# A graph network with routed FFN: tap-pair sums held behind the five-tap split, first moments in halves, low part last

### Which function is being tuned?

```python
# B=8 graphs, N=1024 nodes, D=128 features; adj is 8 x 1024 x 1024
x = x + gnn(layernorm(x), adj)
x = x + ffn(layernorm(x))
# gnn, xn = layernorm(x):
h = relu(bn1(conv1d(xn, 1 tap)))                 # pointwise
x_conv = relu(bn2(conv1d(h, 17 taps, pad 8)) + xn)
s = xn @ w_se.T + b_se                           # 3 numbers per node
A = exp(-|s_i - s_j|^2) * adj
x_nmp = A @ relu(xn @ w_msg.T + b_msg)
gnn = GRU(input=[x_conv, x_nmp], state=xn)
# ffn: the 511 nodes of largest xn2 @ wr + br get gelu(xn2 @ w1 + b1) @ w2 + b2,
# times that weight; then + xn2 for all nodes
```

### What does the change do?

Three things are changed, for the first graph only, except that the order of the three matmuls of the pointwise convolution is changed for all graphs. GpSimd's sums of tap pairs, and with them everything behind them in its program, wait until VectorE has written the low part of the five shared taps (`W_SC`). VectorE takes the statistics of the first graph in two halves of four tiles: it waits for the first half of x, makes its moments, mean and variance, then the second; GpSimd takes each half's power -0.5 as its variance is there. In the pointwise convolution TensorE takes the two matmuls that read the high part of the features first, and waits for their low part only ahead of the third.

```diff
             def inv_std0():
-                pool.wait_ge(agg, 1)
                 for h, done in ((0, rstd0_ok), (1, rstd_ok)):
+                    pool.wait_ge(agg, h + 1)
                     ts = slice(h * TH, (h + 1) * TH)
                     nc.gpsimd.tensor_tensor(rstd[:, ts], ve[:, ts], col(V_EXP, TH), ALU.pow).then_inc(done, 1)
@@ GpSimd
                 differences(b, 0)
                 if first:
+                    pool.wait_ge(wL_ok, W_SC + 1)
                     pairs_of_taps()
                 differences_of_e(b)
@@ VectorE
+            def moments1_of(b, ts):
+                for t in ts:
+                    nc.vector.bn_stats(st[:, 0, t, :], xall[:, b % NX, t, :]).then_inc(stats1, 1)
...
+            def moments0(h):
+
+                dve.wait_ge((x0_in, x_in[0])[h], 16)
+                moments1_of(0, range(h * TH, (h + 1) * TH))
+                mean_and_variance(0, stats1, (h + 1) * TH, slice(h * TH, (h + 1) * TH), h)
...
-            def mean_and_variance(k, stats, n):
+            def mean_and_variance(k, stats, n, ts, turn):
...
-            moments1(0)
-            mean_and_variance(0, stats1, T)
+            moments0(0)
+            moments0(1)
             normalise0()
@@ TensorE
                 for h in range(NH):
+                    w, hs = weight(W_C1), half(h)
+                    wait(pe, xTH_ok, b, NH, h + 1)
+                    MM(Db[h][:, :], w(0), xTH[:, q, hs], start=True, stop=False)
+                    MM(Db[h][:, :], w(1), xTH[:, q, hs], start=False, stop=False)
                     wait(pe, xTL_ok, b, NH, h + 1)
-                    three(Db[h][:, :], weight(W_C1), xTH[:, q, half(h)], xTL[:, q, half(h)],
-                          True, True).then_inc(c1_ps, 1)
+                    MM(Db[h][:, :], w(0), xTL[:, q, hs], start=False, stop=True).then_inc(c1_ps, 1)
```

More of the change, by code:

```diff
@@ L535, in inv_std2 @@
             def inv_std2():
-                pool.wait_ge(agg, 2)
+                pool.wait_ge(agg, NH + 1)
                 nc.gpsimd.tensor_tensor(rstd2[:, B - 1, :], ve[:, :], col(V_EXP, T), ALU.pow).then_inc(rstd2_ok, 1)
@@ L928, in moments1 @@
                     dve.wait_ge(rstd_ok, b)
[L929 to L934, removed]
+                dve.wait_ge(x_in[b % 2], 16 * (b // 2 + 1))
+                moments1_of(b, range(T))
+            def moments0(h):
+                dve.wait_ge((x0_in, x_in[0])[h], 16)
+                moments1_of(0, range(h * TH, (h + 1) * TH))
+                mean_and_variance(0, stats1, (h + 1) * TH, slice(h * TH, (h + 1) * TH), h)
             def moments2(b):
@@ L940, in moments2 @@
                     nc.vector.bn_stats(st[:, 1, t, :], xall[:, b % NX, t, :]).then_inc(stats2, 1)
-            def mean_and_variance(k, stats, n):
-                (me, mo), (ve_, vo) = ((st[:, k, :, i], st[:, k, :, i + 3]) for i in (1, 2))
+            def mean_and_variance(k, stats, n, ts, turn):
+                (me, mo), (ve_, vo) = ((st[:, k, ts, i], st[:, k, ts, i + 3]) for i in (1, 2))
                 dve.wait_ge(stats, n)
[L946 to L954, removed]
+                TT(msum[:, ts], me, mo, ALU.add)
+                TT(mdif[:, ts], me, mo, ALU.subtract)
+                TS(vsum[:, ts], ve_, 1.0 / D, EPS, ALU.mult, ALU.add).then_inc(mom1, 1)
+                dve.wait_ge(mom1, turn + 1)
+                TS(mean[:, ts], msum[:, ts], 0.5, None, ALU.mult)
+                STT(mdif[:, ts], mdif[:, ts], 0.25, mdif[:, ts], ALU.mult, ALU.mult)
+                STT(vsum[:, ts], vo, 1.0 / D, vsum[:, ts], ALU.mult, ALU.add).then_inc(mom2, 1)
+                dve.wait_ge(mom2, turn + 1)
+                TT(ve[:, ts], vsum[:, ts], mdif[:, ts], ALU.add).then_inc(agg, 1)
             def normalise0():
@@ L1323, in ffn_step @@
                     moments2(B - 1)
-                    mean_and_variance(1, stats2, T * B)
+                    mean_and_variance(1, stats2, T * B, slice(0, T), NH)
                 elif not last:
```

### Where does the old version spend its time?

One profiled execution on the slowest core, in us unless ns is written; L12 is line 12 of the kernel. 1 busy time (PEld: TensorE's weight loads), 2 busy tenths in 40 slices (PEclk: granted clock), 3 DMA queues, 4 the chain that ended last, 5 costly groups with the idle time before them and its releaser, 6 DMA issues.

```text
span 562.3 us, 9026 instructions
## 1 busy us (share of the span) xinstructions
PE 545.6 (97%) x2964; PEld 416.6 (74%) x2964; DVE 475.0 (84%) x1048; ACT 354.9 (63%) x616; POOL 275.7 (49%) x346
## 2 busy tenths in 40 slices
PE   7799999999999999999999999999999999899996
PEld 3786798678966896689767986798678966666663
DVE  6987478679898989899898989899979987978722
ACT  4856475856686577747674857575856673555552
POOL 2740354325358344834484546654545365536552
PEclk9999999999999999999999999999999999899999
DMA  8602700180008300650047001800171006402111
GB/s 274 278 2 76 300 0 2 45 308 23 2 0 270 142 2 1 193 220 1 1 124 289 1 2 52 323 2 1 46 283 46 1 1 191 148 16 81 36 36 61
DMA packets 33339, 54.52 MB, mean 97 GB/s; under 512 B 2098, under 2 KB 23051, under 8 KB 33166
## 3 DMA queue, kind: packets, MB, share of 16 engines
q1 hardware_dynamic: 29710, 48.42, 24.7%
q0 software_dynamic: 3584, 5.54, 2.8%
HBM read 44.21 MB, written 13.43 MB: 103 GB/s over the span
## 4 chain that ended last, share of the span: by engine, by line
PE 86%; DVE 8%; ACT 3%; DMA 2%; issue 1%; SPq 0%; DVEq 0%; ACTq 0%
PE N L1504 20%; PE M L1481 10%; PE C L1355 7%; PE C L1357 7%; PE C L1356 7%; PE D L1475 5%; PE N L1609 5%; PE N L1355 4%; PE N L1356 3%; PE N L1357 3%; ACT hab L674 2%; DVE tr L1014 2%; PE M L1356 2%; PE M L1355 2%; PE M L1357 2%; PE D L1355 2%
## 5 line engine op out<-in xcount | busy, mean ns | idle before, releaser
L780 ACT ACTIVATE tr<-D 128x512 f32<-128x512 f32 x128 | 76.4, 597 | 76.9 <-PE D L1475 75.2
L1481 PEld LDWEIGHTS M<-cst,adjb 128*128 128x128 f32 x512 | 63.9, 141 | 35.2 <-issue 21.2
L1475 PE MATMUL D<-V,U 128*128 128x512 f32 x128 | 89.3, 698 | 0.0
L1481 PE MATMUL M<-cst,adjb 128*128 128x128 f32 x512 | 76.8, 273 | 0.6 <-DVE ga L1101 0.6
L578 POOL DMA_INDIRECT sel<-R,ridx x56 | 61.1, 1090 | 16.0 <-issue 14.0
L1504 PE MATMUL N<-ga,msgF 128*128 128x512 f32 x128 | 64.2, 594 | 0.0
L1504 PE MATMUL N<-tz,msgF 128*128 128x512 f32 x128 | 64.2, 594 | 0.0
L1355 PE MATMUL C<-zR,wc 128*128 128x256 f32 x208 | 60.6, 291 | 0.6 <-DVE zR L1023 0.6
L1356 PE MATMUL C<-zR,wc 128*128 128x256 f32 x208 | 58.7, 282 | 0.0
L1357 PE MATMUL C<-zR,wc 128*128 128x256 f32 x208 | 58.6, 282 | 0.0
L1131 DVE TENSOR_SCALAR_CACHE_REDUCE junk<-W,R 128x1024 bf16<-128x1024 f32 (+3 forms) x64 | 51.7, 808 | 3.9 <-ACT W L742 3.9
(11 more groups left out here) (236 smaller groups left out, 1527.6 us busy)
## 6 DMA issues: line engine op xcount, KB each, us to landing
adjb<-in_adj SPq DMA_DIRECT2D x8, 4096.0 KB, 14.9
adjb<-sel SPq DMA_DIRECT2D x7, 516.0 KB, 5.3
xall<-in_x SPq DMA_DIRECT2D x7, 512.0 KB, 5.2
out<-R SPq DMA_DIRECT2D x7, 512.0 KB, 3.5
R<-in_conv_w SPq DMA_DIRECT2D x1, 1088.0 KB, 8.6
sel<-R,ridx POOLq DMA_INDIRECT x56
xall<-in_weights SPq DMA_DIRECT2D x1, 832.0 KB, 11.0
xall<-in_x SPq DMA_DIRECT2D x2, 256.0 KB, 2.9
```

The costliest lines, as they stand in the source:

```text
L780: nc.scalar.activation(E[:, u % NE, :], Db[u % NH][:, :], ACT.Exp, scale=-1.0).then_inc(exp_ok, 1)
L1475: MM(Db[h][:, :], U[:, t * P:(t + 1) * P], V[:, half(h)], start=True, stop=True).then_inc(d_ps, 1)
L1481: i = TR(Mb[h][:, k * P:(k + 1) * P], adjb[:, h * TH + k, t * P:(t + 1) * P], ident)
```

### How long did it take before?

| what | value |
|---|---|
| time, median of 3 runs | 564.93 us (564.66 to 565.52) |
| profiled execution: its own time, its span | 564.87 us, 562.3 us |
| TensorE matmul busy | 545.6 us (97%) |
| VectorE busy | 475.0 us (84%) |
| ScalarE busy | 354.9 us (63%) |
| GpSimd busy | 275.7 us (49%) |
| mean granted TensorE clock | 0.996 of full |
| TensorE's longest wait for another's result in the first 60 us | 2.7 us, for VectorE's low part of taps (L994) before the first group of the convolution |

### What did the forecast say?

TensorE is 97% busy, so only time lost in the opening can be won. About 2 us won early is waited for again, leaving about 0.2 us gained: 564.7 us, no change, range 563.6 to 565.8.

### Faster or slower?

Run time went up by 0.53%.

The changed kernel takes 567.64 us (median of 5 runs, 567.25 to 568.53), against 564.93 us before on the same chip. The ratio is 1.0053, with a 95% interval of 1.004 to 1.0066: it is slower by about 2.7 us. The profiled execution took 567.64 us with a span of 565.8 us; TensorE was busy 546.9 us (545.6 before), and its mean granted clock was 0.992 (0.996 before).

The account below looks back on a forecast made before the run.

Parts of the forecast that it names:

- VectorE and GpSimd hinder each other: In the opening, the 260-column low part takes 1.50 us beside GpSimd's tap-pair sums and 0.41 us later.
- The convolution starts about 2 us sooner: With GpSimd held back, the five taps end near 17.0 us instead of 19.2, so TensorE starts the convolution sooner.
- VectorE's idle time for the pairs eats this gain: Second pair sum ends at 20.9 us instead of 18.5, ScalarE's pair copy near 22.0; VectorE idles some 2 us.
- the even differences end near 27.2 us: VectorE's remaining opening work plus about 0.5 us of GpSimd gives 27.2 us, against 27.07 before minus the overlap of neighbours.
- the pairs' low part, put at 1.1 us: VectorE's low part of the tap pairs, behind ScalarE's pair copy, was counted as unhindered by GpSimd, 1.1 us.
- The 0.5 us allowed for GpSimd: About 0.5 us of GpSimd work between VectorE's last opening parts, added in the sum to 27.2 us.
- TensorE begins the common even taps at 25.52 us as before: TensorE began the common even part at 25.52 us and wants the even differences near 27.3 us.
- the strongest way to the slow side: Even differences and distance operands, served by ScalarE 2.4 us later, hold TensorE 1.5 us longer: 566.4 us; slower, chance 0.13.
- The halved moments and the low part last bring nothing: First features come forward, but ScalarE takes up the taps only at 11.87 us, the first relu behind; counted as nothing.

Follow-up runs that it names:

- the first four experiments: Changed kernel without GpSimd's wait, 564.59 us; kernel before with that wait alone, 568.86; changed kernel with common part ahead of pairs, 565.28, with 12 extra matmuls, 566.05.

### Why was the prediction wrong?

The forecast was 564.7 us, no change, in a range from 563.6 to 565.8; the kernel took 567.64, slower by 0.53%.

The main cause is that holding GpSimd's pair sums delays a copy that has nothing to do with them. ScalarE's program has the 256-column copy of the convolution's common part behind the pair taps, and TensorE waits for that copy before the common even taps (`conv_even_common`). It ended at 26.94 us instead of 24.87, TensorE stood idle for 4.0 us, and it started these taps at 27.05 instead of 25.52, 1.5 us later. With this copy alone moved ahead of the pairs in ScalarE's program, TensorE went on at 25.52 us as before; the median was 565.28 us, and half of the executions took 563.8 to 564.6 us. The second half of the loss is the clock: behind the gap of 4.0 us the granted clock was at its lower level (0.50 of full, 1.2 instead of 2.4 GHz) for some 3.4 us. With 12 matmuls without use put in the gap of the changed kernel and nothing else altered, the clock stayed at 1.00 there in the profiled execution and the kernel took 566.05 us, 1.6 less. With the copy moved and 8 such matmuls it took 564.54 us, not to be told from the kernel before (ratio 0.9983 to 1.0002).

Point by point:

- *VectorE and GpSimd hinder each other, as if one waited for the other's whole instruction.* Right. Without GpSimd beside it the 260-column low part took 0.42 us instead of 1.50; with the wait taken out of the changed kernel it took 1.49 again, and ended 0.29 us after GpSimd's second pair sum (18.02 and 17.73), as in the kernel before it ended 0.30 us after the first. The Trainium skill (SBUF — State Buffer, Who interferes with whom) calls the port pair of these two engines an exclusive lock, which a VectorE instruction with two inputs in SBUF needs as well; the trace agrees, since the message bias, whose main input is in PSUM, took 1.27 us for its two instructions of 512 columns beside GpSimd, and another of 512 columns with its main input in PSUM took 0.74 by itself with GpSimd idle.
- *The convolution starts about 2 us sooner.* Right, and a little more: 16.70 instead of 19.25 us.
- *VectorE's idle time for the pairs eats this gain, and the even differences end near 27.2 us.* Right in the end, with one term wrong: the pair sums ended at 20.6 us (20.9 forecast), VectorE idled 2.27 us, and the differences' low part ended at 27.22. But the pairs' low part, put at 1.1 us without GpSimd beside it, took 2.18, as GpSimd's differences ran beside it. The 0.5 us allowed for GpSimd covered half of that, and ScalarE's pair copy, done at 21.7 instead of 22.0, and the overlap of neighbours the rest. That the end came out to 0.02 us is in part luck.
- *TensorE begins the common even taps at 25.52 us as before, and the next thing it wants is the even differences near 27.3.* This step failed: it began them at 27.05 us. The sum followed VectorE's and GpSimd's programs only. I had seen that ScalarE would be 2.4 us late from the pair copy on, but I asked of the even differences and the distance operands alone whether TensorE would wait for them, and took no account of the common part. The code of `conv_even_common` names it, and in the kernel before it had only 0.65 us to spare (25.52 - 24.87), where it now came 2.1 us later. I named this lateness as the strongest way to the slow side with 566.4 us and a chance of 0.13, but by way of the wrong operands: with the copy moved ahead, ScalarE began the distance operands 1.5 us later than before (26.29 and 24.76), and five of ten executions still took 563.8 to 564.6 us.
- *No term for the clock.* It was missing, though the sum itself moved TensorE's idle time to a new place: the work began 2 us sooner and the wait behind it ended no sooner. In the changed kernel the clock was worth 1.6 us, as much as the later start. The length of a gap alone would not have given it: the kernel before had a gap of 2.7 us and its profiled execution stayed at 1.00 behind it, while a gap of 2.5 us, with the copy moved, was followed by 0.50 in the profiled execution.
- *The halved moments and the low part last bring nothing, as ScalarE is held by the transfer of the taps, landing at 11.87 us.* The opening did gain some 0.6 us, put at nothing. In the changed kernel ScalarE took up the taps at 11.21 us without waiting, as they had landed 6.6 us after their issue instead of 8.6. With GpSimd's wait alone and these two parts left out, the copy of the common part started at 27.00 us, against 26.38 with them. With the two parts alone the gain was lost again on VectorE behind GpSimd (the convolution started at 19.23 us, 19.25 before), and the kernel took 564.59 us, not to be told from before (ratio 0.9985 to 1.0004).

### What carries over to other kernels?

When an instruction is made to wait, follow each engine that reads its result down its own program. For every result that comes behind it there, compare when it will be ready with when its own reader needs it: here an unrelated copy with 0.65 us to spare, made 2.1 us late, turned the delay into a wait. When TensorE gets early work sooner but its next input is no sooner there, it gets a longer gap; count the clock's fall behind that gap beside the wait itself. If a gap can't be closed, compare the price of the low clock with that of a few matmuls in it.

### What was not expected of the hardware?

A gap on TensorE lowers the clock in some executions of one kernel and not in others. With the common part moved alone there was a gap of 2.5 us: 5 of 10 executions had a mean clock of 0.995 or more and took 563.8 to 564.6 us, and the others 0.992 or less and 566.0 us or more. With 8 matmuls put in that gap all ten took 563.9 to 565.0 us. After the gap of 4.0 us in the changed kernel all five executions had 0.990 to 0.992. The Trainium skill (TensorE: Matmul & The Clock Gate, What's actually happening) says of the start of a kernel that the number of slow matmuls varies from run to run; the traces here agree behind a gap, with 17 slow matmuls (0.21 us apart instead of 0.12) in the changed kernel and 28 with GpSimd's wait alone, both after 4.0 us. The kernel before has a gap of 2.7 us, and its executions beside the first four experiments ran from 564.3 to 566.1 us at mean clocks of 0.992 to 0.997; that its gap is the reason was not tried. The mean clock of an execution holds other stretches too: in the profiled execution of the kernel before the clock was 1.00 in the opening and 0.88 from 490 to 500 us, where the changed kernel had 0.83.

How long the clock stays low differs too. In the profiled execution with GpSimd's wait alone it was still 0.50 from 31 to 33 us behind a gap of the same 4.0 us, and that execution took 569.5 us where the shortest of this kernel took 567.4:

```profile
31.00:33.00 2.00, 2.00 (x11) 2.00 (x11) 2.00 (x4) 2.00 (x4) 0.00 (x0) 0.50 0.00 0
```

What parts a long stretch of low clock from a short one stays open.
